# A float32 down projection split into three fp32r passes, in a six-layer local-attention tower

## The diff under test

The down projection becomes three fp32r products as well: `W2h Gh + W2h Gl + W2l Gh`. Once a layer, in the step of the third sequence, ScalarE copies W2 to W2h and GpSimd subtracts to get W2l. In every step with an FFN ScalarE copies the three parts of G to Gh, and VectorE subtracts to get Gl. The buffers that only the global steps use (PrX, PTX, qz and bias) are laid over memory that the local steps use; Pr and PT lose their third tile, so they become contiguous. The clearing of qz moves from GpSimd to VectorE. The hunks left out change names, waits and allocations in the same way.

```diff
--- before.py
+++ after.py
@@ -129,21 +129,30 @@
         Wo = sb("Wo", [P, PAIRS, DIM])
         with ExitStack() as before_stack:
             gu = before_stack.enter_context(nc.sbuf_tensor("gu", [P, SEQS * TT, DIM], f32))
+        with ExitStack() as global_only:
+            PrX = global_only.enter_context(nc.sbuf_tensor("PrX", [P, 2, 2, 2, P], f32))
+            PTX = global_only.enter_context(nc.sbuf_tensor("PTX", [P, 2, 2, P], f32))
+            qz = global_only.enter_context(nc.sbuf_tensor("qz", [P, 2, 2, P], f32))
         W1h = sb("W1h", [P, KD, 2 * HID], f32r)
-        W2 = sb("W2", [P, MT, DIM])
+        with ExitStack() as raw_weights:
+            W2 = raw_weights.enter_context(nc.sbuf_tensor("W2", [P, MT, DIM], f32))
+        W2l = sb("W2l", [P, MT, DIM], f32r)
+        W2h = sb("W2h", [P, MT, DIM], f32r)
         with ExitStack() as before_stack:
             hT = before_stack.enter_context(nc.sbuf_tensor("hT", [P, KD, SEQS, SEQ], f32))
         with ExitStack() as raw_weights:
             W1raw = raw_weights.enter_context(nc.sbuf_tensor("W1raw", [P, KD, 2 * HID], f32))
         W1l = sb("W1l", [P, KD, 2 * HID], f32r)
-        G = sb("G", [P, MT, SEQ])
+        with ExitStack() as raw_hidden:
+            G = raw_hidden.enter_context(nc.sbuf_tensor("G", [P, MT, SEQ], f32))
+        Gl = sb("Gl", [P, MT, SEQ], f32r)
+        Gh = sb("Gh", [P, MT, SEQ], f32r)
 
         tab = sb("tab", [P, TT, 4, DH])
         qks = sb("qks", [P, 2, DH])
         par = sb("par", [P, DEPTH, 18])
         bO = sb("bO", [P, KD])
 
-        bias = sb("bias", [P, HALF], f32r)
         pick = sb("pick", [P, 6], f32r)
         onesN = sb("onesN", [P, P])
         idb = sb("idb", [P, P], bf16)
@@ -160,20 +169,18 @@
 
         ssq = sb("ssq", [P, 2, 4 * 8])
         rn = sb("rn", [P, 2, 4 * 8])
-        nt = sb("nt", [P, 4 * 8])
         minus_half = sb("minus_half", [P, 1])
         V = sb("V", [P, TT, INNER])
 
         qT = sb("qT", [P, 2, 2, SEQ])
         kT = sb("kT", [P, 2, 2, SEQ])
-        qz = sb("qz", [P, 2, 2, P])
-        Pr = sb("Pr", [P, 2, 2, 2, 3, P])
+        Pr = sb("Pr", [P, 2, 2, 2, TT, P])
 
         nm = sb("nm", [P, 2, 8])
         nx = sb("nx", [P, 4])
         rs = sb("rs", [P, 2, 12])
         rr = sb("rr", [P, 2, 8])
-        PT = sb("PT", [P, 2, 2, 3, P])
+        PT = sb("PT", [P, 2, 2, TT, P])
         Vm = sb("Vm", [P, INNER])
         OT = sb("OT", [P, PAIRS, SEQ])
 
@@ -184,6 +191,8 @@
         ry = sb("ry", [P, TT])
         rt = sb("rt", [P, TT])
         bG = sb("bG", [P, MT])
+        with ExitStack() as global_only:
+            bias = global_only.enter_context(nc.sbuf_tensor("bias", [P, HALF], f32r))
         xnh = sb("xnh", [P, KD, SEQ], f32r)
         xnl = sb("xnl", [P, KD, SEQ], f32r)
 
...
@@ -269,6 +279,13 @@
             if b.a.kind == "L":
                 return a_qT, n + SEQS - UNITS * SEQS
             return (a_qT, b.n_a + 1) if u == 0 else (v_qT, (UNITS - 1) * b.n_a + u)
+
+        def parts(slot):
+
+            m = 2 * (slot - 3)
+            if m + 1 < MT - 1:
+                return [(slice(0, P), slice(m, m + 2))]
+            return [(slice(0, P), slice(m, m + 1)), (slice(0, MLAST), slice(m + 1, m + 2))]
 
         def bodies(eng, body):
 
@@ -536,7 +553,7 @@
                 for e in range(2):
                     for x in range(2):
                         at = (2 * e + x) * P
-                        of = Pr[:, u % 2, e, i, x, :] if i < 2 else Pr[:, u % 2, e, x, 2, :]
+                        of = Pr[:, u % 2, e, i, x, :] if i < 2 else PrX[:, u % 2, e, x, :]
                         last = nc.tensor.transpose(ps[:, at:at + P], of, idf[:, :])
                 last.then_inc(pe_pt, 1)
 
@@ -559,7 +576,7 @@
                         p = PT[:, a, e, :, :]
                         mm(to[:, 0:P], V[:, 0, cols], p[:, 0, :], start=True, stop=True)
                         if b.a.kind == "G":
-                            mm(to[:, P:SEQ], V[:, 0, cols], p[:, 2, :], start=True, stop=False)
+                            mm(to[:, P:SEQ], V[:, 0, cols], PTX[:, a, e, :], start=True, stop=False)
                             last = mm(to[:, P:SEQ], V[:, 1, cols], p[:, 1, :], start=False, stop=True)
                         else:
                             mm(to[:, P:P + WINDOW], Vm[:, cols], p[:, 1, 0:WINDOW], start=True, stop=True)
@@ -634,11 +651,13 @@
 
                 if o == 0:
                     take("A1", v_out, b.n_d + 1)
-                    pe.wait_ge(w_2, 32 * (b.d.layer + 1))
-                    pe.wait_ge(v_hid, 3 * (b.n_d + 1))
+                    pe.wait_ge(g_w2l, b.d.layer + 1)
+                    pe.wait_ge(v_gl, 3 * (b.n_d + 1))
+                to, cols = A[1][:, o * SEQ:(o + 1) * SEQ], slice(o * P, (o + 1) * P)
                 for m in range(MT):
-                    last = mm(A[1][:, o * SEQ:(o + 1) * SEQ], W2[:, m, o * P:(o + 1) * P], G[:, m, :],
-                              start=(m == 0), stop=(m == MT - 1))
+                    mm(to, W2h[:, m, cols], Gh[:, m, :], start=(m == 0), stop=False)
+                    mm(to, W2h[:, m, cols], Gl[:, m, :], start=False, stop=False)
+                    last = mm(to, W2l[:, m, cols], Gh[:, m, :], start=False, stop=(m == MT - 1))
                 if o == KD - 1:
                     last.then_inc(pe_w2, 1)
 
...
@@ -869,6 +888,18 @@
                 for k in range(KD):
                     f(W1h[:, k, :], W1raw[:, k, :], ACT.Copy).then_inc(a_w1h, 1)
 
+            def cut_w2(b):
+                act.wait_ge(w_2, 32 * (b.q.layer + 1))
+                f(W2h[:, 0:MT - 1, :], W2[:, 0:MT - 1, :], ACT.Copy)
+                f(W2h[0:MLAST, MT - 1, :], W2[0:MLAST, MT - 1, :], ACT.Copy).then_inc(a_w2h, 1)
+
+            def cut_hidden(b, slot):
+
+                act.wait_ge(v_hid, 3 * b.n_f + slot - 2)
+                for rows, tiles in parts(slot):
+                    last = f(Gh[rows, tiles, :], G[rows, tiles, :], ACT.Copy)
+                last.then_inc(a_gh, 1)
+
             def evac_q(b, u):
 
                 n = UNITS * b.n_a + u
...
@@ -914,7 +945,7 @@
                 for i in range(3 if b.a.kind == "G" else 2):
                     act.wait_ge(pe_pt, part(b, u, i) + 1)
                     act.wait_ge(pe_o, UNITS * b.n_a + u)
-                    to = PT[:, i, :, 0:2, :] if i < 2 else PT[:, :, :, 2, :].rearrange("p a e k -> p e a k")
+                    to = PT[:, i, :, :, :] if i < 2 else PTX[:, :, :, :].rearrange("p a e k -> p e a k")
                     f(to, T[i % 2][:, :].rearrange("p (e x k) -> p e x k", e=2, x=2), ACT.Copy).then_inc(a_pt, 1)
 
             def warm_table(b, i, kind):
@@ -990,6 +1021,7 @@
                 later = next_cuts(b)
                 start = b.q is not None and isinstance(b.q.seq, int) and b.q.seq == 0
                 second = b.q is not None and b.q.kind == "L" and isinstance(b.q.seq, int) and b.q.seq == 1
+                third = b.q is not None and b.q.kind == "L" and isinstance(b.q.seq, int) and b.q.seq == 2
                 if b.a is None and start:
                     for x in later:
                         cut_qkv(*x)
@@ -1038,9 +1070,14 @@
                     evac_q(b, 3)
                 if b.q:
                     evac_chunk(b, 6)
+                if ffn:
+                    cut_hidden(b, 3)
+                if b.q:
                     evac_chunk(b, 7)
                 if b.a:
                     evac_p(b, 2)
+                if ffn:
+                    cut_hidden(b, 4)
                 if later and not start:
                     cut_qkv(*later[1])
                 if b.a:
@@ -1048,6 +1085,10 @@
                 if b.q:
                     evac_chunk(b, 8)
                     evac_chunk(b, 9)
+                if ffn:
+                    cut_hidden(b, 5)
+                if third:
+                    cut_w2(b)
                 if b.a:
                     evac_p(b, 3)
                 if later and not start:
@@ -1078,6 +1119,7 @@
                     keep_norm(s - 1)
             pairs(act, embed)
             act.wait_ge(pe_n, SEQS)
+            act.wait_ge(qz_zeroed, 1)
             keep_norm(SEQS - 1)
             bodies(act, body)
             def restore(i, e):
...
@@ -1305,6 +1347,14 @@
                         G[0:n, m, :], A[UP_BANK[slot]][0:n, (m % 2) * SEQ:(m % 2 + 1) * SEQ],
                         par[0:n, ds(b.f.layer, 1), 4 + m], G[0:n, m, :], ALU.add, ALU.mult)
                 last.then_inc(v_hid, 1)
+
+            def hidden_low(b, slot):
+
+                dve.wait_ge(a_gh, 3 * b.n_f + slot - 2)
+                for rows, tiles in parts(slot):
+                    last = v.tensor_tensor(Gl[rows, tiles, :], G[rows, tiles, :], Gh[rows, tiles, :].bitcast(f32),
+                                           ALU.subtract)
+                last.then_inc(v_gl, 1)
 
             def add_attention(b):
                 if b.a.kind == "G":
@@ -1442,6 +1492,8 @@
                     hidden(b, 4)
                 if b.a:
                     maxima(b, 3)
```

(46 more changed lines are left out.)

## The computation

```python
def ffn_layer(x, g, bln, W1, b1, W2, b2):
    ...
    hg = xn @ W1 + b1
    a, gate = jnp.split(hg, 2, -1)
    return a * jax.nn.gelu(gate, approximate=False) @ W2 + b2
for i in range(DEPTH):
    x = attn_layer(shift_tokens(x), Wqkv[i], q_scale[i], k_scale[i], Wo[i]) + x
    x = ffn_layer(shift_tokens(x), ln_g[i], ln_b[i], W1[i], b1[i], W2[i], b2[i]) + x
```

## Baseline

| quantity | value |
|---|---|
| median of 3 runs | 3542.87 us (3537.3 to 3544.73) |
| the profiled execution | 3538.89 us, span 3537.1 us, granted TensorE clock 0.995 |
| TensorE (PE) busy | 3272.2 us, 93% |
| VectorE (DVE) busy | 2651.5 us, 75% |
| ScalarE (ACT) busy | 2164.2 us, 61% |
| GpSimd (POOL) busy | 1762.3 us, 50% |
| the chain that ended last | PE 56%, ACT 16%, DVE 15%, issue 12% |

### Its profile

How to read it: one execution, slowest core, us unless ns; L and a number is a source line. 1 busy time by engine, 2 the same in 40 slices (tenths; PEclk the granted TensorE clock), 3 DMA queues, 4 the chain that set the end, 5 groups by cost and what they waited for, 6 DMA issues and landing times.

```text
span 3537.1 us, 84952 instructions
## 1 busy us (share of the span) xinstructions
PE 3272.2 (93%) x28000; PEld 2798.4 (79%) x28000; DVE 2651.5 (75%) x8031; ACT 2164.2 (61%) x6535; POOL 1762.3 (50%) x1088
## 2 busy tenths in 40 slices
PE   3899897999999999999999999999999999999997
PEld 2777776788878888888888788888888888888886
DVE  6776778777787777777777777777777777777774
ACT  2555556666675656566666756566666667565653
POOL 5211124645465555556455655555564556555550
PEclk9999999999999999999999999999999999999999
DMA  4000010000001000100000010001000000100001
GB/s 110 4 5 6 3 46 32 1 1 0 12 29 37 2 0 0 41 13 25 1 0 12 30 37 2 0 0 41 14 25 1 0 12 29 37 2 0 0 0 48
DMA packets 45091, 58.42 MB, mean 17 GB/s; under 512 B 15632, under 2 KB 32012, under 8 KB 44696
## 3 DMA queue, kind: packets, MB, share of 16 engines
q1 hardware_dynamic: 43288, 50.84, 4.6%
q0 software_dynamic: 1536, 4.20, 0.4%
HBM read 50.83 MB, written 4.19 MB: 16 GB/s over the span
## 4 chain that ended last, share of the span: by engine, by line
PE 56%; ACT 16%; DVE 15%; issue 12%; ACTq 1%; DVEq 0%; DMA 0%; POOL 0%; POOLq 0%; SPq 0%
PE S L582 10%; PE A L468 6%; PE A L470 5%; PE A L469 5%; PE A L640 5%; PE O L560 3%; ACT L923 3%; PE T L488 3%; DVE t L1239 3%; ACT Pr L908 3%; ACT PT L918 3%; DVE qr L1235 3%; PE T L540 2%; PE S L628 2%; ACT G L938 2%
## 5 line engine op out<-in xcount | busy, mean ns | idle before, releaser
L1535 POOL TENSOR_TENSOR qr<-qr,t 128x512 f32<-128x512 f32 x448 | 592.9, 1324 | 1074.0 <-DVE t L1239 1074.0
L908 ACT ACTIVATE Pr<-Pr,nm 128x128 f32<-128x128 f32 x1536 | 594.7, 390 | 341.3 <-DVE nm L1178 341.3
L468 PE MATMUL A<-Wh,xsh 128*128 128x512 f32 x1344 | 578.2, 430 | 14.5 <-DVE xT L1331 14.5
L470 PE MATMUL A<-Wh,xsl 128*128 128x512 f32 x1344 | 532.5, 396 | 0.0
L469 PE MATMUL A<-Wl,xsh 128*128 128x512 f32 x1344 | 531.8, 396 | 0.0
L1544 POOL TENSOR_TENSOR rn<-ssq,minus_half 128x32 f32<-128x32 f32 x96 | 520.8, 5425 | 0.0
L1178 DVE CUSTOM_DVE_ANT_0 Pr<-S,mk 128x128 f32<-128x128 f32 x1920 | 425.1, 286 | 37.2 <-issue 37.0
L1556 POOL TENSOR_TENSOR qr<-qr,rn 128x512 f32<-128x512 f32 x384 | 441.4, 1180 | 7.5
L582 PE MATMUL S<-OT,Wo 128*128 128x256 f32 x1792 | 415.5, 380 | 7.7 <-DVE G L1304 5.2
L918 ACT ACTIVATE PT<-T 128x512 f32<-128x512 f32 x480 | 261.3, 595 | 216.1 <-PE T L540 216.1
L582 PEld LDWEIGHTS S<-OT,Wo 128*128 128x128 f32 x1792 | 335.3, 190 | 58.3 <-DVE G L1304 6.1
(11 more groups left out here) (148 smaller groups left out, 7964.0 us busy)
## 6 DMA issues: line engine op xcount, KB each, us to landing
Wraw<-in_l_wqkv SPq DMA_DIRECT2D x72, 256.0 KB, 2.9
W1raw<-in_l_w SPq DMA_DIRECT2D x6, 1364.0 KB, 5.9
Wo<-in_l_wo SPq DMA_DIRECT2D x6, 1024.0 KB, 5.6
W<-in_l_w SPq DMA_DIRECT2D x6, 640.0 KB
kept<-hT SPq DMA_DIRECT2D x8, 256.0 KB, 2.5
qr<-kept SPq DMA_DIRECT2D x1, 2048.0 KB, 8.2
tab<-in_tab_l SPq DMA_DIRECT2D x6, 256.0 KB, 3.4
Wraw<-in_wq SPq DMA_DIRECT2D x4, 256.0 KB, 6.1
```

The lines of the kernel that those rows point to most:

```text
L468: mm(ps[:, :], xsh[:, k, toks], Wh[:, k, kind, cols], start=(k == 0 and b.q.kind == "L"), stop=False)
L470: last = mm(ps[:, :], xsl[:, k, toks], Wh[:, k, kind, cols], start=False, stop=(k == KD - 1))
L908: last = f(x, x, ACT.Exp, bias=nm[:, u % 2, i:i + 1], scale=-1.0, accum_out=rs[:, u % 2, i:i + 1])
L1535: p.tensor_tensor(chunk(slot), chunk(slot), t2[:, slot % 2, :], ALU.add).then_inc(g_add, 1)
```

## Measured

The kernel now needs 1.8% more time.

The change makes the kernel slower: 3603.05 us against 3541.45 us (medians of four executions each), a ratio of 1.0178 with a 95% interval of 1.016 to 1.0195. The prediction had 3559 us, with a range up to 3580.

What follows compares the result with a forecast made beforehand. TensorE, busy 93% of the span, was taken to set the pace in a local step; 3543 us less 34 us for shorter down projections plus 50 us of waits for W2 gave 3559 us, range 3538 to 3580.

Steps and rivals of the forecast that it cites:

- The saving of the three passes: Down projection on TensorE as 18 passes a run: 0.7 us a step, over 48 sequences of six layers and eight sequences -34 us.
- The wait for the low part of W2: Start of each layer's fourth step: TensorE stands about 8.3 us for GpSimd's split of W2, six times, +50 us.
- The price of the wait: TensorE's stand for W2 entered the sum as about 8.3 us, six times: +50 us.
- The added ScalarE and VectorE work: Three ScalarE copies and three VectorE subtractions a step (0.69 us a subtraction) cost little themselves; both engines idle late in it.
- The slip of GpSimd's work: Two subtractions ahead of the second norm delay GpSimd's last work by about 1.4 us, its scaling ending at 1687.1, not 1685.66.
- The strongest way to the other side: TensorE gains 0.96 us a step (46 us), GpSimd's wait mostly made up or halved (25 us): 3522 us; chance of faster 0.14.

## Afterwards

### Why the prediction was wrong

The forecast was 3559 us, slower by 16 us, and the kernel took 3603 us, slower by 62 us. The side was right, and the saving and the wait that the sum was made of came nearly as forecast. The step that failed is that the sum had no other term: the wait was priced at its length alone, and the added work of ScalarE, VectorE and GpSimd at nothing but that wait. By the profiled executions the kernel grew by 70 us, some 54 us more than the sum had: about 12 us of half clock behind the wait, 17 us in the third steps of the layers, 20 us in their last and first steps, and 6 us before the first local attention was added to the residual. (For the steps, this is their growth and the 0.7 us each that they were to save.)

- **The saving of the three passes, 34 us: right where nothing else set the pace.** It was read from the up projection's passes, and an undisturbed step fell from 59.99 us to 59.26 us, 0.73 us, where 0.7 us was forecast. The first run of a step's down projection took 2.22 us as 18 fp32r passes, and 2.60 us as float32.
- **The wait for the low part of W2, 8.3 us a layer and 50 us in all: right.** It measured 7.97 us in the layer shown and 47.4 us over six layers. TensorE stood until GpSimd's subtraction was done, GpSimd had its scaling of Q and K ahead of it, and nothing later made up for the wait.
- **The price of the wait was taken to be its length: wrong.** While TensorE stood, its granted clock fell from 1.00 to 0.50 (2.4 to 1.2 GHz), and it was still 0.50 when the products started: the same 18 passes took 3.98 us instead of 2.22 us. With products that nothing reads put into the wait, the clock stayed at 1.00, the six fourth steps lost 14.4 us of their length (2.1 us of it by an earlier start of the down projection, 12.3 us with the clock), and the kernel took 3586 us. The Trainium skill, "TensorE: Matmul & The Clock Gate", Part 1, describes a gate that lets the array run at 1.2 or 2.4 GHz by how busy it has been of late; the trace agrees, with 0.50 behind the wait and 1.00 again some 5 us after the products started.
- **The added ScalarE and VectorE work was said to cost little by itself, as both engines idle late in a step: right in the middle of a layer, wrong near its border.** In the middle VectorE worked 3.1 us more in a step that became shorter. The slip of GpSimd's work by 1.4 us came as forecast, but it was followed only to W2. The same slip moved the split of W1 in the third step of each layer onto VectorE's two scalings: 3.60 us instead of 2.15 us, TensorE's wait 2.52 us instead of 1.04 us, and half clock behind it. The third steps grew by 12.4 us. With two of VectorE's new subtractions moved behind the second norm the scalings took 2.16 us again, the third steps shrank by 9.3 us, and the kernel took 3586.65 us. The Trainium skill, "GPSIMD Engine Reference", section 1, says that GpSimd shares its SBUF interfaces with VectorE, with contention for VectorE's instructions that read two SBUF inputs; the trace agrees, with 3.60 us beside GpSimd's subtraction and 1.29 us while GpSimd is idle.
- **The last and first steps of a layer, around the load of the next layer's weights, grew by 2.1 and 9.6 us, and the forecast had them shorter.** Part of it is shown: in the first steps TensorE's waits for VectorE's gated values ahead of the output projection grew from 2.2 to 8.0 us, and with the two subtractions moved they were 2.1 us and these steps 6.2 us shorter. The waits at the turns of the loop over the layers grew too (10.3 us ahead of the transposes of Q and K, before 5.0 us for K). Their cause, and that of the last steps, stays open.
- **The stretch up to the first local attention's addition grew by 5.7 us, which the forecast did not have.** In the profiled execution the clock fell four times in the global layer, each time in a wait of TensorE of 2.56 to 2.63 us or just behind it, and near the layer's end TensorE was 5.6 us later than in the kernel before. Waits of 2.56 to 2.64 us stand at the same four places in the kernel before and in the run with products put into the W2 wait, without a fall; with both moves, and the same global layer, the clock fell at all four again. What sets the falls off stays open.
- **The strongest way to the other side, 3522 us, by a saving of 0.96 us a step and a wait made up later or half as long (25 us): did not come.** The saving was 0.73 us, and the step behind the wait was longer than its neighbours by 10 us, not by some 4.

The main cause of the measured outcome is the wait for the low part of W2 together with the half clock behind it. With only that split moved earlier the fourth steps fell by 61.3 us (417.7 to 356.4) and the kernel took 3550.39 us, 1.0027 of the kernel before. With the two subtractions moved as well it took 3533.85 us, 0.9977 of the kernel before. So the three passes gain, though 7 us and not 34, and the changed kernel lost by where the preparation of their operands was put.

### What to carry to other kernels

When an operand gets a new preparation, find the engine that makes it, what stands ahead of it in that engine's order, and when an in-order TensorE asks for it; a free slot 24 us earlier in its program (19.2 us ahead of the step's end instead of 5.2 us behind it) was worth 53 us here. Price a long new wait on TensorE at its length and the half clock behind it (8.0 + 2.0 us here). And when work on one engine slips, follow every later piece of that engine, also those that the change does not touch.

### What the runs showed of the hardware that was not expected

Behind a wait of 8 us TensorE worked for another 4 to 6 us before its granted clock was 1.00 again. The clock also fell in or just behind a wait of 2.5 to 2.6 us in all six third steps of the changed kernel, but with products that nothing reads in the W2 wait in four of six, and with the split of W2 moved earlier in two of six, although the wait was there each time; with the products, a third step with a wait of 2.54 us, at a granted clock of 1.00 throughout, took 61.9 us. GpSimd's two-input subtraction stretched two VectorE multiplications from 1.29 us, which they take while GpSimd is idle, to 2.15 us when it ran beside them for about 1.0 us, and to 3.60 us when it did for about 3.1 us.
